# A graph network kernel of four layers: the beginning of the first layer rebuilt

## The diff under test

- The weights are loaded in two parts: the first layer's ahead of x, the rest behind it.
- The target scores of layer 0 are made by VectorE: TensorE spreads W times a_dst over the partitions, VectorE multiplies x by it and sums over the features. The projections of layer 0 then have 64 columns instead of 66.
- The exponentials of the 16 columns of target scores are taken in one pair of instructions of 128 x 16 instead of four pairs of 128 x 4. An exponential on one column is put ahead of ScalarE's first work.
- The spread maximum is read from the accumulator bank directly, without a copy.
- Only the first group's values are made ahead of the blocks. The other three, the later layers' copies, norms and shifts, and the masks made from the identity go between the blocks (`beside_first_dve`).
- On TensorE, source products 1 to 3 and the later layers' products go inside the first group of blocks, and the norm's product into the second.

```diff
+            sp.dma_start(wts[:, 0:LW], weights_in[:, 0:LW]).then_inc(w_loaded, 16)
             sp.dma_start(x[:, :, :], x_in.rearrange("p (t f) -> p t f", f=F)).then_inc(x_loaded, 16)
-            sp.dma_start(wts[:, :], weights_in).then_inc(w_loaded, 16)
+            sp.dma_start(wts[:, LW:], weights_in[:, LW:]).then_inc(w_rest_loaded, 16)
...
+        def first_weights_act(act):
+
+            act.wait_ge(shift_ready, 3)
+            act.wait_ge(d_ready, NG)
+            act.activation(b_col[:, 0, :], d_col[:, :], ACT.Exp, bias=shift[:, 0, 2:3],
+                           scale=1.0 - slopes[0]).then_inc(b_ready, NG)
+            act.activation(val[:, SLOT[0], :, F], d_col[:, :], ACT.Exp, bias=shift[:, 0, 3:4],
+                           scale=slopes[0]).then_inc(weight_ready, NG)
...
             act.wait_ge(consts_ready, 1)
+            act.activation(warm[:, :], cst[:, 0:1], ACT.Exp)
             for g in range(NG):
                 turned_act(act, turn_at(0, g), g)
             row_act(act, 0, 0)
-            for g in range(NG):
-                weights_act(act, 0, g)
+            first_weights_act(act)
...
-            c = shift[:, al, 0:1]
+            c = shift[:, al, 0:1] if al else psum[:, SMALL, 384:385]
...
+        def beside_first_dve(dve, n):
+
+            if n in (1, 4, 7):
+                values_dve(dve, 0, (n + 2) // 3)
+            if n == 9:
+                dve.wait_ge(w_rest_loaded, 16)
+                for al in range(1, NL):
+                    o = al * LW + 2 * F
+                    dve.tensor_copy(w_ext[:, al, 0:F], wts[:, al * LW:al * LW + F])
+                    dve.tensor_copy(a_rep[al][:, 0:PART], wts[:, o:o + 1].to_broadcast([F, PART]))
+                    last = dve.tensor_copy(a_rep[al][:, PART:PART + 2], wts[:, o:o + 2])
+                last.then_inc(arep_ready, 1)
+            if n == 11:
+                dve.wait_ge(ident_ready, 1)
+                dve.tensor_scalar(hide[:, :], ident[:, :], HIDE, None, ALU.mult)
+                dve.tensor_copy(identh[:, :], ident[:, :])
+                dve.tensor_copy(identb[:, :], ident[:, :]).then_inc(consts_ready, 1)
+            if n == NT + 1:
+                dve.wait_ge(wa_done, 2)
+                for al in range(1, NL):
+                    turned = psum[0:F, SRC, (al - 1) * 256:(al - 1) * 256 + PART + 2]
+                    dve.tensor_copy(w_ext[:, al, F:F + 2], turned[:, PART:PART + 2]).then_inc(wcopy_ready, 1)
+                    dve.tensor_copy(w_src[:, al, :], turned[:, 0:PART]).then_inc(wcopy_ready, 1)
+                dve.wait_ge(wcopy_ready, 2 * NL - 1)
+                dve.tensor_tensor(w_dst2[:, 1:NL], w_ext[:, 1:NL, F + 1], w_ext[:, 1:NL, F + 1],
+                                  ALU.mult).then_inc(wsq_ready, 1)
+            if n == NT + 5:
+                dve.wait_ge(wnorm_done, 1)
+                dve.tensor_copy(w_norm[:, 1:NL], psum[:, SRC, 0:NL - 1]).then_inc(wnorm_ready, 1)
+            if n == NT + 15:
+                dve.wait_ge(bound_ready, 1)
+                for al in range(1, NL):
+                    shift_dve(dve, al)
...
             dve.wait_ge(w_loaded, 16)
...
+            o = 2 * F
+            dve.tensor_copy(a_dst, wts[:, o + 1:o + 2].to_broadcast([F, PART]))
+            dve.tensor_copy(a_rep[0][:, 0:PART], wts[:, o:o + 1].to_broadcast([F, PART])).then_inc(arep_ready, 1)
             dve.wait_ge(wa_done, 1)
...
+            dve.tensor_copy(w_src[:, 0, :], psum[0:F, SMALL, PART:2 * PART]).then_inc(wcopy_ready, 1)
+            dve.wait_ge(x_loaded, 16)
+            dve.tensor_tensor(x_dst, x[:, :, :], psum[:, SMALL, 0:F].unsqueeze(1).to_broadcast([PART, NT, F]),
+                              ALU.mult).then_inc(xd_ready, 1)
+            dve.wait_ge(xd_ready, 1)
+            dve.tensor_reduce(d_col[:, :], x_dst, AX_X, ALU.add).then_inc(d_ready, NG)
             dve.wait_ge(d_ready, NG)
             dve.tensor_reduce(dmax[:, :], d_col[:, :], AX_X, ALU.max).then_inc(dmax_part, 1)
...
+
+                if al == 0 and g == 0 and jt in (1, 5, 8):
+                    src_pe(pe, 0, {1: 1, 5: 2, 8: 3}[jt])
+                if al == 0 and g == 0 and jt == 12:
+                    pe.wait_ge(val_ready, NG)
+                    pe.wait_ge(arep_ready, 2)
+                    for n in range(1, NL):
+                        last = pe.matmul(psum[0:F, SRC, (n - 1) * 256:(n - 1) * 256 + PART + 2],
+                                         wts[:, n * LW + F:n * LW + 2 * F], a_rep[n], start=True, stop=True)
+                    last.then_inc(wa_done, 1)
+                if al == 0 and g == 1 and jt == 3:
+                    pe.wait_ge(wsq_ready, 1)
+                    pe.matmul(psum[:, SRC, 0:NL - 1], ones[:, :], w_dst2[:, 1:NL], start=True,
+                              stop=True).then_inc(wnorm_done, 1)
...
+            pe.wait_ge(arep_ready, 1)
+            pe.wait_ge(w_loaded, 16)
+            pe.matmul(psum[:, SMALL, 0:F], a_dst, wts[:, F:2 * F], start=True, stop=True)
+            pe.matmul(psum[0:F, SMALL, PART:2 * PART], wts[:, F:2 * F], a_rep[0][:, 0:PART], start=True,
+                      stop=True).then_inc(wa_done, 1)
             pe.wait_ge(ident_ready, 1)
             pe.wait_ge(x_loaded, 16)
...
+            for g in range(2):
                 turn_pe(pe, turn_at(0, g), x, g, x_loaded, 16)
...
+            pe.wait_ge(wcopy_ready, 1)
+            src_pe(pe, 0, 0)
+            for g in range(2, NG):
+                turn_pe(pe, turn_at(0, g), x, g, x_loaded, 16)
+            wh_pe(pe, 0, 0)
             pe.wait_ge(dmax_part, 1)
...
+            pe.transpose(psum[0:1, SMALL, 0:PART], dmax[:, :], ident[:, :]).then_inc(dmax_turned, 1)
+            wh_pe(pe, 0, 1)
             pe.wait_ge(dmax_one, 1)
...
+            pe.matmul(psum[:, SMALL, 384:385], ones[0:1, :], dmax1[:, :], start=True, stop=True).then_inc(dmax_spread, 1)
+            wh_pe(pe, 0, 2)
+            wh_pe(pe, 0, 3)
             for al in range(NL):
```

More of the change, by code:

```diff
@@ L74, in graph_layers @@
         wts = sb("wts", [F, NL * LW + 2 * E], F32)
-        a_rep = [prob[0:F, 0, al, 0:PART + 2] for al in range(NL)]
+        a_rep = [prob[0:F, 3, al, 0:PART + 2] for al in range(NL)]
+        a_dst = prob[0:F, 3, NL, 0:PART]
+        x_dst = prob[:, 3, NL + 1:NL + 3, :].rearrange("p t i -> p (t i)").rearrange("p (t f) -> p t f", f=F)
         w_src = sb("w_src", [F, NL, PART], F32)
@@ L103, in graph_layers @@
         dmax = sb("dmax", [PART, 1], F32)
+        warm = sb("warm", [PART, 1], F32)
         dmax1 = sb("dmax1", [1, 1], F32)
@@ L140, in tiles, with wh_bank @@
             return slice(g * GT, (g + 1) * GT)
+        SMALL = 3
+        def wh_bank(al, g):
+            return (0, 1, 2, SRC)[g] if al == 0 else WH
         def src_bank(k):
-            return psum[:, (SRC, WH, TR, MISC)[k] if k < NG else SRC, :]
+            return psum[:, (TR, WH, MISC, TR)[k] if k < NG else SRC, :]
         def turn_bank(n):
@@ L152, in graph_layers @@
         w_loaded = sem("w_loaded")
+        w_rest_loaded = sem("w_rest_loaded")
+        xd_ready = sem("xd_ready")
         adj_loaded = [sem(f"adj_loaded{n}") for n in range(NG * 4)]
@@ L169, in graph_layers @@
         dmax_spread = sem("dmax_spread")
-        dmax_ready = sem("dmax_ready")
         shift_ready = sem("shift_ready")
@@ L634, in d_dve @@
             dve.wait_ge(wh_done, al * NG + g + 1)
-            dve.tensor_copy(d_col[:, tiles(g)], wh(g if al == 0 else WH)[:, :, F + 1]).then_inc(d_ready, 1)
+            dve.tensor_copy(d_col[:, tiles(g)], wh(WH)[:, :, F + 1]).then_inc(d_ready, 1)
         def values_dve(dve, al, g):
@@ L640, in values_dve @@
             v_g = val[:, SLOT[al], tiles(g), :]
-            dve.tensor_tensor(v_g[:, :, 0:F], wh(g if al == 0 else WH)[:, :, 0:F],
+            if al == 0:
+                dve.wait_ge(wh_done, g + 1)
+            dve.tensor_tensor(v_g[:, :, 0:F], wh(wh_bank(al, g))[:, :, 0:F],
                               v_g[:, :, F:F + 1].to_broadcast([PART, GT, F]), ALU.mult).then_inc(val_ready, 1)
@@ L688, in blocks_dve @@
                     block_dve(dve, *groups[n // NT], n % NT)
+                if first == 0:
+                    beside_first_dve(dve, n)
                 for k, (al, g) in enumerate(groups):
@@ L831, in _ @@
             dve.wait_ge(w_loaded, 16)
[L832 to L837, removed]
-            dve.wait_ge(wa_done, 1)
-            for al in range(NL):
-                dve.tensor_copy(w_ext[:, al, F:F + 2], psum[0:F, al, PART:PART + 2]).then_inc(wcopy_ready, 1)
@@ L841, in _ @@
[L841 to L848, removed]
@@ L850, in _ @@
-            for g in range(NG):
-                d_dve(dve, 0, g)
+            o = 2 * F
+            dve.tensor_copy(a_dst, wts[:, o + 1:o + 2].to_broadcast([F, PART]))
+            dve.tensor_copy(a_rep[0][:, 0:PART], wts[:, o:o + 1].to_broadcast([F, PART])).then_inc(arep_ready, 1)
+            dve.wait_ge(wa_done, 1)
```

(48 more changed lines are left out.)

## The program it belongs to

```python
Wh = inputs @ W
e = (Wh @ a_src)[:, None] + (Wh @ a_dst)[None, :]
e = jnp.where(e > 0, e, ALPHA * e)
scores = jnp.where(adj > 0, e, NEG_BIG)
attention = jax.nn.softmax(scores, axis=1)
h_prime = attention @ Wh
return jax.nn.elu(h_prime)
...
x = _layernorm(x + _L0_gnn_ref(x, adj, L0_gnn_W, L0_gnn_a), axis=-1)
x = _layernorm(x + _L1_gnn_ref(x, adj, L1_gnn_w_k, L1_gnn_w_q), axis=-1)
x = _layernorm(x + _L2_gnn_ref(x, adj, L2_gnn_W, L2_gnn_a), axis=-1)
x = _layernorm(x + _L3_gnn_ref(x, adj, L3_gnn_W, L3_gnn_a), axis=-1)
```

## Where the time went without the edit

| | |
|---|---|
| median of three runs | 432.67 us |
| profiled execution, its span | 433.5 us |
| TensorE busy | 407.6 us, 94% |
| VectorE busy | 301.4 us, 70% |
| ScalarE busy | 181.0 us, 42% |
| GpSimd busy | 67.1 us, 15% |

### One profiled run, no edit

How to read it: one execution, slowest core, us unless ns; L and a number is a source line. 1 busy time by engine, 2 the same in 40 slices (tenths; PEclk the granted TensorE clock), 3 DMA queues, 4 the chain that set the end, 5 groups by cost and what they waited for, 6 DMA issues and landing times.

```text
span 433.5 us, 7489 instructions
## 1 busy us (share of the span) xinstructions
PE 407.6 (94%) x3043; PEld 234.9 (54%) x3043; DVE 301.4 (70%) x709; ACT 181.0 (42%) x217; POOL 67.1 (15%) x104
## 2 busy tenths in 40 slices
PE   8999999978996999998999999999999999899992
PEld 6623344334343677777999999884333333333330
DVE  2296999868587899995323223566698887699993
ACT  3140754756683988889980000222203113211001
POOL 8000366761000000000000001111010110101111
PEclk9669999979897999999999999999999999999998
DMA  8999000000000000000000000000000000000000
GB/s 123 107 107 107 4 0 2 1 1 2 0 0 2 0 2 2 2 2 2 3 2 3 2 3 2 3 2 0 0 2 0 0 0 2 0 1 12 14 0 24
DMA packets 3137, 5.82 MB, mean 13 GB/s; under 512 B 352, under 2 KB 928, under 8 KB 3104
## 3 DMA queue, kind: packets, MB, share of 16 engines
q0 software_dynamic: 2304, 4.20, 9.7%
q1 hardware_dynamic: 800, 1.15, 0.8%
HBM read 17.41 MB, written 0.52 MB: 41 GB/s over the span
## 4 chain that ended last, share of the span: by engine, by line
issue 73%; PE 20%; POOL 5%; DVE 1%; POOLq 0%; ACT 0%; DVEq 0%; ACTq 0%
PE psum L944 13%; POOL rstd L335 2%; PE psum L901 2%; POOL v L333 2%; PE psum L890 1%; PE psum L880 1%; PE psum L1106 1%; PE psum L909 1%; POOL rstd L267 0%; DVE x L615 0%; PE psum L1114 0%; POOL kq_part L290 0%; PE psum L928 0%; POOL h_scaled L276 0%; POOL k_stack L300 0%
## 5 line engine op out<-in xcount | busy, mean ns | idle before, releaser
L944 PE MATMUL psum<-prob,val 128*65 128x512 f32 x384 | 172.4, 601 | 0.4 <-DVE prob L560 0.4
L560 DVE SCALAR_TENSOR_TENSOR prob<-r_row,b_col,adj 128x512 f32<-128x512 f32 x192 | 135.0, 748 | 0.0
L944 PEld LDWEIGHTS psum<-prob,val 128*65 128x65 f32 x384 | 51.5, 139 | 106.8 <-issue 77.3
L1086 PEld LDWEIGHTS psum<-val,prob 128*128 128x128 f16 x1536 | 86.3, 97 | 3.5 <-issue 2.3
L1086 PE MATMUL psum<-val,prob 128*128 128x128 f16 x1536 | 87.2, 218 | 1.0 <-DVE e L707 1.0
L1097 PE MATMUL psum<-adj,hide 128*128 128x512 fp8e4 x128 | 52.4, 410 | 2.7 <-ACT r_row L408 1.6
L333 POOL TENSOR_TENSOR v<-mv,powers 128x4 f32<-128x4 f32 x12 | 6.6, 546 | 307.9 <-DVE mv L597 307.9
L341 ACT ACTIVATE xT<-psum 64x512 f32<-64x512 f32 x16 | 9.1, 589 | 105.3 <-PE psum L880 105.3
L1098 PE MATMUL psum<-r_row 72*128 72x512 bf16 (+1 forms) x128 | 52.4, 410 | 0.0
L709 DVE TENSOR_REDUCE e<-psum 128x256 f32<-128x512 f32 x12 | 8.3, 691 | 47.2 <-PE psum L1086 47.2
L1024 PEld LDWEIGHTS psum<-val,prob 128*128 128x128 f16 x512 | 31.0, 97 | 8.9 <-issue 2.2
(11 more groups left out here) (120 smaller groups left out, 363.6 us busy)
## 6 DMA issues: line engine op xcount, KB each, us to landing
adj<-adj_t POOLq DMA_DIRECT2D x16, 256.0 KB, 21.0
x<-x_rows SPq DMA_DIRECT2D x1, 512.0 KB, 3.6
out_rows<-x SPq DMA_DIRECT2D x4, 128.0 KB, 1.7
wts<-weights SPq DMA_DIRECT2D x1, 101.5 KB, 5.5
```

Source lines behind the costliest of these rows:

```text
L560: dve.scalar_tensor_tensor(out=prob[:, g, jt, :], in0=r_row[:, g, :], scalar=b_col[:, al % 2, jt:jt + 1], in1=adj[:, g, jt, :], op0=ALU.ma ...
L944: last = pe.matmul(psum[0:FV, k % 2, :], val[:, SLOT[al], jt, :], prob[:, g, jt, :], start=(jt == 0), stop=(jt == NT - 1))
L1086: last = pe.matmul(product_sums(k, q), prob16[:, g, jt, a, q * PART:(q + 1) * PART], val16[:, (n + 1) % 2, jt, 0:HALF], start=(q == 0 and ...
```

## Forecast, written ahead of the run

TensorE was taken to bound the kernel once blocks run, a serial chain ahead of them; -8.4 + 3.3 + 2.6 = -2.5 us gave 430.2 us, range 425.5 to 433.8.

## Measured

Change in run time: +0.35%.

The change made the kernel slower. Over 20 executions each, the median went from 433.68 us (432.04 to 435.75) to 435.10 us (434.27 to 437.60), ratio 1.0035, 95% interval 1.0019 to 1.0051. A later comparison gave 434.94 against 433.15 us, ratio 1.0059, interval 1.0030 to 1.0088.

The account below looks back on a forecast made before the run.

Parts of the forecast that it names:

- earlier first product: Ahead of layer 0's blocks: the shortened serial chain puts the first product at 16.5 to 19 us, 6 to 8.4 us earlier.
- products now inside the blocks: TensorE, first group: three source products, two preparation products and the norm, formerly in the chain's shadow, cost about 3.3 us.
- half clock in the block passes: Layer 0's blocks: after a clock fall they spend about ten us at half clock instead of five, 2.6 us more.
- The moved side work is mostly hidden in VectorE's idle time: VectorE, first group: about 3.5 us of copies and 1.2 us of values mostly hidden, against 4.4 us idle.
- its strongest way to a loss: Layer 0: early clock fall, source products 1.7 us each, VectorE's norm stop starves TensorE; 434.5 us; any slower outcome 0.19.
- the steps of its chain: Serial chain ahead of the blocks: weights, projections, maximum, shift, exponentials; its summed steps put the first product at 16.5 to 19 us.
- a pause ahead of the first block: TensorE before layer 0's first block: a new pause lets the clock fall to half again; if it held, some 5 us more gain.

## Looking back

### Why the prediction failed

The forecast was a gain of 2.5 us (430.2 us, at worst 433.8); the measured time was 435.10, slower by 0.35%.

**The main cause.** VectorE's order holds a wait for TensorE, ahead of its copy of the later layers' norm, at a place where VectorE needs its lead. After six blocks of the second group it stands until TensorE has done the fourth block there, 3.26 us, although the first group's sums, its next work, have been ready since 41.85 us. It goes on at 43.92 us only two blocks ahead. From there on neither engine has slack: a group takes VectorE 15.6 to 15.8 us (sums taken at 43.46, 59.07 and 74.85 us before) and TensorE about 15.5 (32 passes of 0.435 us are 13.9, the rest are small products). So the delay is carried through the layer. With only that copy placed four blocks later the kernel took 432.71 us instead of 434.94 on the same chip, 2.23 us less, and VectorE took the last sums at 87.6 to 87.8 instead of 90.1 us. The same wait, with no work, put into the kernel before raised its median from 432.76 to 436.65 us; in its trace VectorE took up the first sums 2.38 us later after their turning back than without it. The remaining 1.5 us of that median's rise are not explained.

**The terms of the sum, measured.** The first three rows, by the traces, go up to the point where TensorE turns back the first group's sums:

| term | forecast, us | measured, us |
|---|---|---|
| earlier first product | -8.4 | -5.14 |
| products now inside the blocks | +3.3 | +3.81 |
| half clock in the block passes | +2.6 | -0.24 |
| sum | -2.5 | -1.57 |
| VectorE's stop for the norm | nothing | about +2.5 |

The three terms that the forecast added up come out within 1 us of its sum, but by luck: the start was 3.3 us too favourable and the clock 2.8 us too unfavourable. What turned the gain into a loss is the last row, 2.50 us between the traces with the stop and without it, 2.23 us between the medians; moved work on VectorE makes the rest, up to the last sums taken 1.43 us later than before.

**The moved side work is mostly hidden in VectorE's idle time.** This is the step that failed; the sum had nothing for it. The amount of the work mattered little: the kernel with the norm's copy four blocks later holds all of it and is level with before. A sum of busy time against idle time doesn't see waits that come with the moved work. VectorE's idle time was 4.4 us in one piece before; it became 4.47 and 3.26 us in two. The first piece ended at 37.2 us, ahead of the turned-back sums for which VectorE would have waited anyway; the second kept it from sums that were ready. The forecast did name this as one part of its strongest way to a loss, with 434.5 us: that VectorE, stopped for the norm, loses its lead and starves TensorE. That part came true; its other parts, an early fall of the clock and source products of 1.7 us each, did not (they took 1.20, 1.12 and 1.12 us). It gave 0.19 to any slower outcome. It deserved more: VectorE's pace per group and the place of the wait could both be read beforehand.

**The earlier start.** Forecast: first product at 16.5 to 19 us, and the sum took the best end of that range, 8.4 us, where its other end would have left a gain of 0.1 us. Measured 19.80, 5.14 us earlier than before. The direction was right, the size wrong. The forecast didn't lay out the steps of its chain, but it let the clock fall only in a pause ahead of the first block, so it had TensorE at full pace until then. After the change TensorE was at the lower of its two levels, 1.2 GHz, until about 23.6 us. The profile's windows don't say so: they print a granted clock of 1.00 from the start to a fall at about 92 us. The passes do: block passes took 0.85 us until 23.4 us and 0.43 later. In the trace of before, too, the printed clock is 1.00 up to a fall just after 13 us, but the turning of x ran at the low pace (0.226 us for a pass of 128 columns, about a quarter of the 0.85 us of a 512-column pass at that pace):

```profile
4.97 3.62 PE L880 MATMUL psum<-ident,x 128*64 128x128 f32 x16
```

Only from 11 to 13 us did the projections there run at full pace, 12 passes in the microsecond from 12 us instead of 6 or 7. The Trainium skill says in "TensorE: Matmul & The Clock Gate", Part 1, that the default state is the throttled one, at 1.2 GHz, and that activity releases it. The low pace at the start of all traces here agrees. The same part of the Trainium skill warns that clock events in the trace have been observed to be unreliable on trn2. Here the 1.00 printed ahead of the first fall was misleading, while later on printed clock and pace agree (0.50 and 0.85 us a pass from 25 to 29 us before, 1.00 and 0.43 us from 31 us on). At the low pace the four groups of projections take 7.6 us, so TensorE was never free between 5.9 and 19.87 us, and with all projections ahead of the blocks no product could start sooner, however short the chain on VectorE.

**What is given back on TensorE.** Forecast 3.3 us for source and preparation products inside the blocks; measured 3.81. Nearly right. With the source products ahead of the blocks instead, the kernel took 436.08 us (4 executions), so moving them did no visible harm; TensorE reached its full pace 5 us later in that run, so what the place is worth at an equal clock stays open.

**A fall of the clock costs 2.6 us more.** Wrong. There was no pause and no fall: after the change four block passes ran at half pace (19.80 to 23.41 us), before six (24.94 to 30.1). The same 36 passes took 0.24 us less than before.

**Where the rest of the gain is.** Without the stop, VectorE takes the first sums 1.52 us earlier than before and the last 1.07 us earlier. Of the 0.45 us between, 0.29 are lost in the second group, which now holds the copy of the norm and six shifts, 0.45 us together, and 0.16 at the end of the layer. The gain of 1.07 us is in the traces only. By the medians this kernel is level with before (0.9997, 0.9973 to 1.0020): one microsecond is 0.25%, within that interval. And both traces of before are of its longer executions (about 435 us, the usual ones take about 433), so the two balances against before, 1.43 us later with the stop and 1.07 earlier without it, hold for those traces. The cost of the stop doesn't rest on them.

### What to carry to other kernels

When small work is moved into the slack of a busy engine, place its waits as carefully as its work: for each wait, write down how far the other engine has come by then, and ask what ready work stands behind it. Where two engines need nearly the same time per group, a lead that is lost is not regained: here 3.26 us of standing still cost 2.2 to 2.5 us, though the engine had stood idle for 4.4 us before the change as well. And check the printed clock against the duration of a pass of known size before a chain of TensorE steps is costed.

### What the runs showed of the hardware

- In these traces the granted clock prints 1.00 from the start up to the first fall, whatever the pace. After the change the passes of 512 columns took 0.85 us at 20 us and 0.43 us at 25 us, both at a printed 1.00:

```profile
20.00:21.00 1.00, 1.00 (x2) 0.32 (x2) 1.00 (x3) 0.00 (x0) 0.00 (x0) 1.00 1.15 117
...
30.00:31.00 1.00, 1.00 (x4) 0.34 (x3) 1.00 (x3) 0.74 (x2) 0.00 (x0) 1.00 1.03 111
```

- TensorE reached the full pace at different times with the same instructions. In both traces of the kernel before it ran at full pace from 11 to 13 us, fell just after 13 and came back at 30. In the kernel before with the stop added, whose instructions are the same up to there, it stayed at the low pace until 30.9 us: 32 projection passes took 7.09 us from 11.04 us on, where in the trace of before they took 5.15 us from 10.91 us on. That moved the first product by 2.1 us. The window from 12 us, before and then with the stop, shows 12 passes against 6, both at a printed 1.00:

```profile
12.00:13.00 1.00, 1.00 (x12) 1.00 (x10) 0.22 (x2) 0.00 (x0) 0.00 (x0) 1.00 1.10 111
```

```profile
12.00:13.00 1.00, 1.00 (x6) 1.00 (x6) 0.00 (x0) 0.00 (x0) 0.00 (x0) 1.00 1.07 109
```


- The same kernel's executions lie up to 3.7 us apart (432.04 to 435.75 before), more than the whole effect studied here. Only stretches between fixed points of the traces, and medians of many executions, tell it.
